# A cross-attention block and two local-attention/MLP layers in one kernel: weighted values of the local attention issued four heads at a time, groups placed anew

## The chip, the cores and the metric

The kernel runs on 1 core of one Trainium2 chip. The time is that of the whole launch in microseconds of the device; three runs of the kernel before gave a median of 3380.43 us (3379.76 to 3384.66).

## What is computed

`x` has 8 sequences of 512 tokens with 512 channels, all float32. First a cross-attention, then two layers of local attention and a gated MLP:

```
x = x + xattn(layernorm(x), ctx, mask)     # 16 heads of 32, 77 keys, masked, softmax
x = x + ffn(layernorm(x))                  # two layers:
    h = shift_token(x)                     # second half of the channels one token late
    q, k, v = split(h @ wqkv)              # 8 heads of 64
    q, k = rotary_xpos(l2norm(q) * qs, l2norm(k) * ksc)
    sim = 8 * q @ k.T   within 256 tokens, causal;  o = softmax(sim) @ v
    x = x + o @ wo
    h = layernorm(shift_token(x)) * lg + lb
    a, g = split(h @ w1 + b1)              # 1365 hidden units
    x = x + (a * gelu(g)) @ w2 + b2
```

## The kernel before

Five blocks run one after the other, each with its own buffers, semaphores and instruction streams, and a barrier of all engines between them: `cross_attention_block`, then for each of the two layers `local_attention_block` and `mlp_block`. In each block a loop goes over the 8 sequences. Nothing is scheduled by a compiler: each engine's stream is written out, and semaphores tie the streams.

Large matmuls are three: `matmul3` (L21 to L23) multiplies high and low parts (hi*hi, hi*lo, lo*hi) that ScalarE (the high part, a copy rounded to `F32R`) and VectorE (the low part, a subtraction) make. Such a matmul has 512 columns; a "group" of 12 of them (K = 4 chunks) fills one PSUM bank.

**Attention blocks.** A sequence is a loop over steps `t`. Step `t` has fixed work for item `t` (local: one head of one 128-token query tile `q`, 32 items; cross: four heads, 16 items) and the groups that the table `ORDER` places there by hand: pairs of (step, label). A label with a prime belongs to the next sequence. `Th` are the transposes of the input, `q`, `k`, `v` the projections, `Tq`, `Tk` the transposes of rotated queries and keys, `Ti` that of the inverse softmax sums, `o` the output projection. All groups use two PSUM banks `gen` in turn, so a group waits until the one two places earlier has been read. In the local block TensorE does in even steps `scores` (L998, two heads side by side in 64 rows of the array each, six matmuls), then, from step 6 on, `weighted_values` (L1024, two heads side by side in 64 columns of the array each), then in each step `transposed_probs` (L1007, three steps late, whole array), then the groups:

```python
for t in range(LAST_STEP + 1):
    if t < ITEMS and t % 2 == 0: scores(n, t)
    if LAG_PV < t <= ITEMS + LAG_PV and t % 2 == 0: weighted_values(n, t - LAG_PV - 1)
    if LAG_T <= t < ITEMS + LAG_T: transposed_probs(n, t - LAG_T)
    for g, label in groups(t, after): ...
```

`scores` writes two banks `s_bank`; VectorE reads them in `lows` (L1165: mask, norm, minimum), ScalarE takes the exponentials (L1089), TensorE transposes, ScalarE (even items) and VectorE (odd, L1172) copy the result to `probT` (a ring of 4), which `weighted_values` reads. The next pair of scores waits for both `lows` of the last pair. VectorE and GpSimd rotate q and k: a product with sines (L1155, L1156, `rot_sin`), a product with cosines (L906, `rot_cos`) and a sum (L912, `turned`). `STATS_STEP`, `INVERT_STEP`, `SCALE_STEP` and `FIRST_PAIR_STEP` of the cross block place work for the softmax sums and the next sequence's first scores (L457) at steps.

**MLP block.** The hidden units go in C = 11 chunks of 128, the last of 85. `up` makes a chunk's two halves (24 matmuls into a pair of banks), ScalarE takes the gelu (L1519), VectorE the product `u` (L1585), ScalarE and VectorE split it (L1524, L1589), and `down` (12 matmuls) of chunk c runs after `up` of chunk c + 1. Banks are handed out as "slots", two banks each, in turn. The transposes of the next sequence's normalised rows (L1450, 16, eight per slot) take two slots: one between `up` of chunk 9 and `down` of chunk 8, one before `up` of chunk 10. VectorE (L1561) brings all four 512-column tiles to `hT_later` ahead of the last chunk's gate; ScalarE and VectorE split them (L1511, L1577) for `up` of chunk 0 of the next sequence.

## Time and profile before

| what | us |
|---|---|
| median of three runs | 3380.43 |
| the profiled execution's own time | 3380.21 |
| its span in the trace | 3378.4 |
| TensorE busy | 3271.4 (97% of the span) |
| VectorE / ScalarE / GpSimd busy | 1675.4 / 1257.4 / 991.3 |
| granted TensorE clock, mean | 0.991 |

Between the profiled execution's time and its span lie 1.8 us that the trace does not cover. A busy TensorE is not one at its peak: matmuls overlap, so what one costs is the distance from its start to the next one's start, not its duration. Where the timeline merges several, "x8" counts records; a float32 matmul that is no transpose leaves two records.

### The profile page before, as it was taken

Reading aid. Unit: us, or ns where it says so; the run is one execution under the profiler, and the core shown is the slowest. Engines: PE = TensorE matmul, PEld = TensorE weight load, DVE = VectorE, ACT = ScalarE, POOL = GpSimd, SP = SyncE. Lnnn points to the kernel's source line nnn. Section 1 sums busy time; section 2 is a strip of 40 time slices with the busy share of each in tenths; the row PEclk is TensorE's granted clock in tenths of the full one; section 3 lists DMA queues with packets and bytes.
Section 4 is the critical chain, followed back from the end, with each engine's and each line's share of the span. In section 5 each row is a group of like instructions: output and inputs, shape, how many; then the busy total and the mean of one; then the engine's idle time right before and its main releaser. Section 6 shows DMA issues by size and latency. Waiting matters only on the chain. (4 is left out here: it accounts for less than half of the span.)

```text
span 3378.4 us, 51340 instructions
## 1 busy us (share of the span) xinstructions
PE 3271.4 (97%) x18976; PEld 2591.9 (77%) x18976; DVE 1675.4 (50%) x3698; ACT 1257.4 (37%) x3132; POOL 991.3 (29%) x851
## 2 busy tenths in 40 slices
PE   7999989999999999999999999999999999999998
PEld 5777767777777778888888777777777788888887
DVE  4566657666666643333333266666666433333331
ACT  4454555555555411111111155555554111111111
POOL 2121215444444380000000054444443811011110
PEclk9999999999999999999999999999999999999999
DMA  2111121000000230000001010000002311111100
GB/s 90 62 54 55 63 88 49 28 28 26 26 26 26 60 100 32 32 32 32 32 32 49 21 46 26 26 26 26 26 26 61 100 32 32 32 32 32 32 13 13
DMA packets 105953, 136.97 MB, mean 41 GB/s; under 512 B 21994, under 2 KB 50650, under 8 KB 105708
## 3 DMA queue, kind: packets, MB, share of 16 engines
q1 hardware_dynamic: 101100, 125.29, 11.1%
q0 software_dynamic: 4608, 8.39, 1.7%
q8 instruction: 156, 2.56, 0.3%
q14 instruction: 89, 0.73, 0.1%
HBM read 83.33 MB, written 50.33 MB: 40 GB/s over the span
## 5 line engine op out<-in xcount | busy, mean ns | idle before, releaser
L1585 DVE SCALAR_TENSOR_TENSOR u_mlp<-up_mlp,b_col_shared,gelu_mlp 128x512 f32<-128x512 f32 (+1 forms) x176 | 132.1, 751 | 882.1 <-ACT gelu_mlp L1519 882.1
L21 PE MATMUL up_mlp<-hT_hi_mlp,w_hi_mlp 128*128 128x512 f32 (+1 forms) x1408 | 552.5, 392 | 10.2 <-DVEq L1570 7.4
L22 PE MATMUL up_mlp<-hT_lo_mlp,w_hi_mlp 128*128 128x512 f32 (+1 forms) x1408 | 550.4, 391 | 0.0
L23 PE MATMUL up_mlp<-hT_hi_mlp,w_lo_mlp 128*128 128x512 f32 (+1 forms) x1408 | 550.3, 391 | 0.0
L1519 ACT ACTIVATE gelu_mlp<-up_mlp,b_col_shared 128x512 f32<-128x512 f32 (+1 forms) x176 | 121.4, 690 | 1035.7 <-PE up_mlp L23 1035.6
L1089 ACT ACTIVATE early_att<-early_att,low_att 128x384 f32<-128x384 f32 (+2 forms) x512 | 273.0, 533 | 222.2 <-DVE low_att L1165 140.8
L1165 DVE CUSTOM_DVE_ANT_0 early_att<-s_bank_att,mask_att,rnorm_att 128x384 f32<-128x384 f32 (+2 forms) x512 | 244.1, 514 | 180.6 <-PE s_bank_att L998 176.7
L21 PE MATMUL gen_att<-w_hi_att,hT_hi_att 128*128 128x512 f32 x768 | 318.6, 415 | 6.5 <-DVE hT_lo_att L1133 2.9
L906 POOL TENSOR_TENSOR stage_shared<-stage_shared,tab_att 128x512 f32<-128x512 f32 x128 | 168.6, 1317 | 515.6 <-ACT stage_shared L1067 515.4
L21 PEld LDWEIGHTS up_mlp<-hT_hi_mlp,w_hi_mlp 128*128 128x128 f32 (+1 forms) x1408 | 261.0, 185 | 75.2 <-DVEq L1570 8.2
L23 PEld LDWEIGHTS up_mlp<-hT_hi_mlp,w_lo_mlp 128*128 128x128 f32 (+1 forms) x1408 | 261.0, 185 | 60.8
L22 PEld LDWEIGHTS up_mlp<-hT_lo_mlp,w_hi_mlp 128*128 128x128 f32 (+1 forms) x1408 | 261.2, 186 | 58.7
L22 PE MATMUL gen_att<-w_lo_att,hT_hi_att 128*128 128x512 f32 x768 | 302.5, 394 | 0.0
L23 PE MATMUL gen_att<-w_hi_att,hT_lo_att 128*128 128x512 f32 x768 | 302.5, 394 | 0.0
L21 PE MATMUL acc_mlp<-w_hi_mlp,u_hi_mlp 128*128 128x512 f32 (+1 forms) x704 | 277.2, 394 | 6.2 <-DVE u_lo_mlp L1589 6.2
L23 PE MATMUL acc_mlp<-w_hi_mlp,u_lo_mlp 128*128 128x512 f32 (+1 forms) x704 | 274.2, 389 | 0.0
L22 PE MATMUL acc_mlp<-w_lo_mlp,u_hi_mlp 128*128 128x512 f32 (+1 forms) x704 | 274.1, 389 | 0.0
L1007 PE MATMUL t_bank_att<-ident,early_att 128*128 128x128 f32 x1152 | 205.3, 286 | 1.0 <-ACT early_att L1089 1.0
L912 POOL TENSOR_TENSOR normal_shared<-stage_shared 128x512 f32<-128x512 f32 x128 | 168.4, 1315 | 96.2 <-DVE stage_shared L1156 93.6
L1589 DVE TENSOR_TENSOR u_lo_mlp<-u_mlp,u_hi_mlp 128x512 fp32r<-128x512 f32 (+1 forms) x176 | 129.5, 736 | 123.0 <-ACT u_hi_mlp L1524 123.0
L918 POOL TENSOR_TENSOR rnorm_att<-sumsq_att,minus_half 128x16 f32<-128x16 f32 x64 | 187.2, 2924 | 5.3
L1024 PE MATMUL o_bank_att<-early_att,v_att 128*64 128x128 f32 x2304 | 182.3, 284 | 1.0 <-DVE early_att L1172 1.0
(178 smaller groups left out, 6132.0 us busy)
## 6 DMA issues: line engine op xcount, KB each, us to landing
stage_shared<-in_L_ffn_w_dram SPq DMA_DIRECT2D x60, 256.0 KB, 3.5
x_cross<-in_x_dram SPq DMA_DIRECT2D x8, 1024.0 KB, 5.8
out_dram<-x_cross SPq DMA_DIRECT2D x32, 256.0 KB, 2.0
z<-z_cross SPq DMA_DIRECT2D x32, 256.0 KB, 2.0
rows_shared<-z SPq DMA_DIRECT2D x8, 1024.0 KB, 5.8
z_att<-z SPq DMA_DIRECT2D x8, 1024.0 KB, 5.4
y<-rows_shared SPq DMA_DIRECT2D x32, 256.0 KB, 2.0
y<-z_att SPq DMA_DIRECT2D x32, 256.0 KB, 2.0
```

What stands on the lines that cost most here:

```text
L21: pe.matmul(out, lhs_hi, rhs_hi, start=first, stop=False)
L22: pe.matmul(out, lhs_hi, rhs_lo, start=False, stop=False)
L23: return pe.matmul(out, lhs_lo, rhs_hi, start=False, stop=last)
L906: pool.tensor_tensor(rot_cos[:, m, :].rearrange("p (h d) -> p h d", d=DH), raw[:, m, :].rearrange("p (h d) -> p h d", d=DH), tab[:, 2 * m, ...
L912: pool.tensor_tensor(turned[:, j % 2, m, :], rot_cos[:, m, :], rot_sin[:, m, :], ALU.add)\
L918: pool.tensor_tensor(rnorm[:, j, :], sumsq[:, j % 2, :], minus_half[:, :], ALU.pow).then_inc(rnorm_done, 1)
L1007: mm = pe.transpose(t_bank[i % 2][:, b * P:(b + 1) * P], prob[:, i % 4, b * P:(b + 1) * P], ident[:, :])
L1024: mm = pe.matmul(o_bank[q % 2][e * DH:(e + 1) * DH, m * P:(m + 1) * P], v[:, q + 1 - blocks + b, (2 * m + e) * DH:(2 * m + e + 1) * DH], p ...
L1089: act.activation(prob[:, i % 4, 0:N], score[:, i % 4, 0:N], ACT.Exp, bias=low[:, i % 4:i % 4 + 1], scale=-1.0, accum_out=total[:, q % 2, h ...
L1165: dve.tensor_tensor_reduce(score[:, i % 4, 0:N], s_bank[i % 2][:, 0:N], mask[:, KEYS - N:KEYS], rnorm[:, q, h:h + 1], 3e38, ALU.add, ALU.m ...
L1585: dve.scalar_tensor_tensor(out=u[0:r, :], in0=bank[pair_of(p, place(c, last))][0:r, :], scalar=b1_col[0:r, 0, c:c + 1], in1=gelu[0:r, :], ...
L1589: dve.tensor_tensor(u_lo[0:r, b, :], u[0:r, :], u_hi[0:r, b, :].bitcast(FP32), ALU.subtract)\
```

## The change

In the local block the weighted values of two pairs of heads are issued together in every fourth step; `probT` becomes a ring of 8. The ring's room comes from `score`, `prob`, `probT`, `scales` sharing one buffer, from `rot_cos` going (the cosine product is written to `turned`, and the sine product is added to it in place), and from `inverse` and `oT` moving to the shared stage. Both `ORDER` tables and four step tables of the cross block are rewritten. In the MLP the second slot of transposes comes behind the last `up`, and VectorE takes its half behind the last gate. Each attention and MLP block's ScalarE stream begins with an activation of one column, and in the local block one weight's high part is made after two transposes' copies instead of ahead of them.

```diff
-    ORDER = [(1, "C0'"), (1, "C1'"), (3, "K0'"), (5, "V0'"), (9, "Th0'"), (9, "Ti0"), (10, "Th1'"),
-             (10, "Th2'"), (12, "Ti1"), (13, "Th3'"), (14, "o0"), (16, "q0'"), (17, "Ti2"), (19, "q1'"),
-             (19, "Ti3"), (20, "q2'"), (23, "o1"), (23, "o2"), (25, "q3'"), (29, "o3")]
+             (10, "Th2'"), (12, "Ti1"), (13, "Th3'"), (14, "o0"), (14, "q0'"), (17, "Ti2"), (19, "q1'"),
+             (19, "Ti3"), (20, "q2'"), (23, "o1"), (23, "o2"), (25, "o3"), (26, "q3'")]
-    FIRST_PAIR_STEP = 26
+    FIRST_PAIR_STEP = 27
-    INVERT_STEP = {6: 0, 10: 1, 14: 2, 18: 3}
-    SCALE_STEP = {10: 0, 15: 1, 19: 2, 23: 3}
+    INVERT_STEP = {6: 0, 10: 1, 14: 2, 17: 3}
+    SCALE_STEP = {10: 0, 14: 1, 19: 2, 23: 3}
...
+            act.activation(prob[:, 3, 0, 0:1], ident[:, 0:1], ACT.Exp)
...
-    ORDER = [(0, "Tq1"), (1, "q2"), (3, "v2"), (3, "Tk1"), (5, "k2"), (6, "Tq2"), (7, "q3"), (9, "k3"),
-             (10, "Tk2"), (10, "v3"), (13, "Ti0"), (16, "Tq3"), (18, "Tk3"), (18, "o0"), (21, "Ti1"),
-             (22, "Th0'"), (22, "Th1'"), (24, "Th2'"), (24, "Th3'"), (26, "q0'"), (27, "o1"), (29, "k0'"),
-             (30, "Ti2"), (31, "Tq0'"), (33, "q1'"), (34, "Ti3"), (35, "v0'"), (35, "Tk0'"), (36, "k1'"),
-             (37, "v1'"), (41, "o2"), (41, "o3")]
+    ORDER = [(0, "Tq1"), (1, "q2"), (2, "v2"), (3, "Tk1"), (5, "k2"), (7, "q3"), (8, "Tq2"), (9, "k3"),
+             (11, "Tk2"), (11, "v3"), (14, "Ti0"), (16, "Tq3"), (18, "Tk3"), (19, "o0"), (21, "Ti1"),
+             (22, "Th0'"), (22, "Th1'"), (24, "Th2'"), (25, "Th3'"), (27, "q0'"), (27, "o1"), (29, "k0'"),
+             (30, "Ti2"), (31, "Tq0'"), (33, "q1'"), (33, "v0'"), (35, "Ti3"), (36, "Tk0'"), (36, "k1'"),
+             (40, "v1'"), (41, "o2"), (41, "o3")]
...
-        early = sb("early", [P, 12 * KEYS])
+        early = sb("early", [P, 16 * KEYS])
...
+        probT = early[:, 8 * KEYS:16 * KEYS].rearrange("p (i n) -> p i n", i=8)
...
-                    pool.tensor_tensor(rot_cos[:, m, :].rearrange("p (h d) -> p h d", d=DH),
+                    pool.tensor_tensor(turned[:, j % 2, m, :].rearrange("p (h d) -> p h d", d=DH),
...
-                    pool.tensor_tensor(turned[:, j % 2, m, :], rot_cos[:, m, :], rot_sin[:, m, :], ALU.add)\
+                    pool.tensor_tensor(turned[:, j % 2, m, :], turned[:, j % 2, m, :], rot_sin[:, m, :], ALU.add)\
...
-                    if LAG_PV < t <= ITEMS + LAG_PV and t % 2 == 0:
+                    if LAG_PV < t - 2 <= ITEMS + LAG_PV and t % 4 == 0:
+                        weighted_values(n, t - LAG_PV - 3)
                         weighted_values(n, t - LAG_PV - 1)
...
+            act.activation(inverseT[:, 0:1], ident[:, 0:1], ACT.Exp)
...
-                if label == "Th0":
+                if label == "Th2":
                     high_part(1)
...
-            return c if c < C - 1 or last else c + 2
+            return c if c < C - 1 or last else c + 1
...
-                    if c == C - 1 and after:
-                        transposes(n + 1, n * SLOTS + (C + 1), C - 1, p, (1,))
                     up(n, p, c, after == 0)
                     if c == C - 2 and after:
                         transposes(n + 1, n * SLOTS + (C + 1), C - 1, p, (0,))
+                    if c == C - 1 and after:
+                        transposes(n + 1, n * SLOTS + (C + 1), C - 1, p, (1,))
...
+            act.activation(gelu[:, 0:1], ident[:, 0:1], ACT.Gelu)
...
-                        transposed(n + 1, n * SLOTS + (C + 1), C - 1, p, hT_later)
+                        transposed(n + 1, n * SLOTS + (C + 1), C - 1, p, hT_later, (0,))
                     gated(n, p, c, after == 0)
+                    if c == C - 1 and after:
+                        transposed(n + 1, n * SLOTS + (C + 1), C - 1, p, hT_later, (1,))
```

How the order of TensorE moves, at steps 22 to 24 of the local block's loop, first before. `s_bank` are scores, `o_bank` the weighted values, `t_bank` the transposed probabilities, `gen_att<-ident,z_att` the groups `Th`; a row stands for equal instructions that follow each other.

```order
L998 MATMUL s_bank_att<-kT_hi_att,qT_hi_att 128x384 x2
L998 MATMUL s_bank_att<-kT_lo_att,qT_hi_att 128x384 x2
L998 MATMUL s_bank_att<-kT_hi_att,qT_lo_att 128x384 x2
L1024 MATMUL o_bank_att<-early_att,v_att 64x128 x6
L1007 MATMUL t_bank_att<-ident,early_att 128x128 x3
L955 MATMUL gen_att<-ident,z_att 128x128 x8
L1007 MATMUL t_bank_att<-ident,early_att 128x128 x3
```

The same steps and the next score pair in the change:

```order
L1001 MATMUL s_bank_att<-kT_hi_att,qT_lo_att 128x384 x2
L1010 MATMUL t_bank_att<-ident,early_att 128x128 x3
L958 MATMUL gen_att<-ident,z_att 128x128 x8
L1010 MATMUL t_bank_att<-ident,early_att 128x128 x3
L1001 MATMUL s_bank_att<-kT_hi_att,qT_hi_att 128x384 x2
L1001 MATMUL s_bank_att<-kT_lo_att,qT_hi_att 128x384 x2
L1001 MATMUL s_bank_att<-kT_hi_att,qT_lo_att 128x384 x2
L1027 MATMUL o_bank_att<-early_att,v_att 64x128 x12
```

Step 22 has lost its weighted values, and step 24 has two pairs of heads in one row. Over both layers TensorE's order has 256 rows of weighted values before and 128 now, with as many instructions.

ScalarE at the start of the second layer's attention block, in the change (in the first layer's the same rows stand without the table load; before, `w_hi_att<-stage_shared` came ahead of all, and a table load stood ahead of the first exponential):

```order
L1114 ACT_TABLE_LOAD
L1114 ACTIVATE inverseT_att<-ident 128x1
L1066 ACTIVATE hT_hi_att<-gen_att 128x512 x2
L1118 ACTIVATE w_hi_att<-stage_shared 128x2048
L1066 ACTIVATE hT_hi_att<-gen_att 128x511 x2
```

The load of the exponentials' table has moved to the block's first instruction, and the weight stands behind the first two copies.

## Rows read from the trace of the kernel before

**Rows 1.** Page, busy time of TensorE: us (share) xinstructions.
```profile
PE 3271.4 (97%) x18976; PEld 2591.9 (77%) x18976; DVE 1675.4 (50%) x3698; ACT 1257.4 (37%) x3132; POOL 991.3 (29%) x851
```

**Rows 2.** Busy by stretch, first attention block: stretch, length, PE, PEld, DVE, ACT, POOL, PEclk, DMA.
```profile
507.60:1183.40 675.80, 662.27 (x4544) 516.08 (x4544) 443.81 (x1112) 362.18 (x963) 318.99 (x236) 0.99 0.10 34
```

**Rows 3.** TensorE's waits, attention loop, 560 to 1160: total us, times, longest.
```profile
PE s_bank_att L998 <- DVE low_att L1165: 0.6, 1, 0.6
```

**Rows 4.** TensorE's waits, first MLP, 1243 to 1944 (later rows left out).
```profile
PE acc_mlp L21 <- DVE u_lo_mlp L1589: 3.4, 9, 1.1
```

**Rows 5.** TensorE's waits, cross block's loop, 60 to 440.
```profile
PE gen_cross L412 <- DVE hT_lo_cross L600: 7.7, 7, 1.1
PE gen_cross L418 <- DVE x_cross L612: 3.9, 6, 0.7
PE s_bank_cross L457 <- ACT prob_cross L539: 3.5, 7, 0.7
```

**Rows 6.** TensorE's timeline, steps 12 to 16: start, us until its last ends, form, records.
```profile
728.24 0.44 PE L1024 MATMUL o_bank_att<-early_att,v_att 128*64 128x128 f32 x4
728.61 0.66 PE L1007 MATMUL t_bank_att<-ident,early_att 128*128 128x128 f32 x4
729.10 0.60 PE L976 MATMUL gen_att<-ident,inverse_att 128*128 128x128 f32 x4
729.63 0.39 PE L998 MATMUL s_bank_att<-kT_hi_att,qT_hi_att 64*128 64x256 f32 x2
...
730.18 0.66 PE L1024 MATMUL o_bank_att<-early_att,v_att 128*64 128x128 f32 x8
730.76 0.66 PE L1007 MATMUL t_bank_att<-ident,early_att 128*128 128x128 f32 x4
731.46 0.44 PE L998 MATMUL s_bank_att<-kT_hi_att,qT_hi_att 64*128 64x384 f32 x2
```

**Rows 7.** VectorE's timeline, end of the second `lows` of that pair.
```profile
731.24 0.08 DVE L1165 DVE_READ_ACCUMULATOR2_ANT low_att<- 128x1 f32 x1
```

**Rows 8.** TensorE's timeline, MLP, around the last chunk's `down`.
```profile
1376.46 0.39 PE L22 MATMUL acc_mlp<-w_lo_mlp,u_hi_mlp 128*128 128x512 f32 x1
1376.69 0.39 PE L23 MATMUL acc_mlp<-w_hi_mlp,u_lo_mlp 128*128 128x512 f32 x1
1377.34 0.50 PE L21 MATMUL acc_mlp<-w_hi_mlp,u_hi_mlp 85*128 85x512 f32 x1 [0.26 <-DVE u_lo_mlp L1589]
1377.67 0.40 PE L22 MATMUL acc_mlp<-w_lo_mlp,u_hi_mlp 85*128 85x512 f32 x1
```

**Rows 9.** VectorE's timeline there: transposes brought out, then low parts.
```profile
1366.91 3.18 DVE L1561 TENSOR_SCALAR stage_shared<-up_mlp,g_col_shared,b_col_shared 128x512 f32<-128x512 f32 x4
...
1377.21 2.49 DVE L1577 TENSOR_TENSOR hT_lo_mlp<-stage_shared,hT_hi_mlp 128x512 fp32r<-128x512 f32 x4
```

**Rows 10.** ScalarE's timeline there: the high parts.
```profile
1376.47 2.18 ACT L1511 ACTIVATE hT_hi_mlp<-stage_shared 128x512 fp32r<-128x512 f32 x4
```

**Rows 11.** ScalarE's timeline, second attention block: its start, and its first exponential.
```profile
1936.96 1.91 ACT L1113 ACTIVATE w_hi_att<-stage_shared 128x2048 fp32r<-128x2048 f32 x1 [7.80 <-SPq L838]
1938.78 1.10 ACT L1062 ACTIVATE hT_hi_att<-gen_att 128x512 fp32r<-128x512 f32 x2
...
1971.62 1.28 ACT L1089 ACT_TABLE_LOAD   x1 [4.08 <-DVE low_att L1165]
1972.91 0.40 ACT L1089 ACTIVATE early_att<-early_att,low_att 128x128 f32<-128x128 f32 x1
```

**Rows 12.** Busy time by stretch, steps 2 and 3 of sequence 0, first and second layer.
```profile
541.57:546.55 4.98, 4.19 (x24) 3.22 (x25) 4.07 (x8) 3.36 (x13) 4.72 (x3) 1.00 0.00 2
1971.87:1979.71 7.84, 5.84 (x23) 4.34 (x24) 3.24 (x8) 4.62 (x14) 5.85 (x4) 0.78 0.01 3
```

**Rows 13.** ScalarE's timeline, first MLP: first copy of the block, and first gelu.
```profile
1185.18 1.45 ACT L1504 ACTIVATE hT_hi_mlp<-up_mlp,b_col_shared,g_col_shared 128x512 fp32r<-128x512 f32 x2 [9.98 <-PE up_mlp L1450]
...
1199.54 0.69 ACT L1519 ACTIVATE gelu_mlp<-up_mlp,b_col_shared 128x512 f32<-128x512 f32 x1 [2.37 <-PE up_mlp L23]
```

More of the change, by code:

```diff
@@ L1443, in transposes @@
                 for t in slots:
-                    if not isinstance(before, int) or before + t > 1:
-                        pe.wait_ge(slot_free, before + (t - 1))
+                    if i:
+                        pe.wait_ge(slot_free, before + (2 * t - 1))
                     for k in (2 * t, 2 * t + 1):
```

33 lines of the change are left out of this document (17 added, 16 removed).

## The prediction

> **What bounds the kernel now.** I read the busy times first. TensorE is busy for 97% of the span and no other engine for more than 50% [rows 1]; in an attention block it is busy 662.27 of 675.80 us while VectorE has 443.81 and GpSimd 318.99 [rows 2]. So time can leave in two ways only: TensorE's idle 107 us (3378.4 - 3271.4), or spacing between matmuls that is counted as busy. The waits of TensorE show how small the first is inside the loops. In 600 us of the attention loop one wait of 0.6 us stands [rows 3]; in the MLP 9 waits for the low part of `u`, 3.4 us [rows 4]; in the cross loop about 15 us over some seven sequences, of three kinds [rows 5]. The rest of the idle time is at the five block starts. The second way is to be seen in the timeline only. The reader is to look there at the distances between starts: the array's shape is written in each row (64\*128 for scores, 128\*64 for weighted values, 128\*128 for all else).
>
> **Weighted values in every fourth step.** A run of weighted values with 4 records reaches from 728.24 to 728.61, 0.37 us; one with 8 from 730.18 to 730.76, 0.58 us [rows 6]. So 4 records cost 0.21 us, and a run has 0.16 us that doesn't depend on its length. Both neighbours of such a run use another shape, so I take the 0.16 us for the change of shape. The order shows 256 runs before and 128 now with the same instructions: 128 x 0.16 = 20.5 us less. Bounds: nothing, if the fixed part belongs to each pair of heads and not to the run; and 128 x 0.37 can't be reached, as the records stay, so 0.16 per run is nearly the top. One run of each sequence, in step 34, stood among whole-array work with no scores beside it; without it two changes of shape go, not one. I add 14 x 0.15 = 2.1 us for it (by the same 0.16). The other moves in the table change neighbours of one shape; taken as 0, between -2 and +2 us.
>
> **What the lighter steps give back.** Scores may follow scores only when VectorE has read both banks. The pairs at 729.63 and 731.46 are 1.83 us apart [rows 6], and the second read ends at 731.32 [rows 7], 0.14 us ahead of the second pair: this is the floor for 256 columns. In that interval (step 14) TensorE had 0.55 (scores, 729.63 to 730.18) + 0.58 + about 0.59 us (four transposes with the way out) = 1.72, so it idled 0.11. Now the run is gone and `Ti0` has come: 0.55 + 0.49 + 0.53 (728.61 to 729.10 to 729.63) = 1.57, which idles 0.26. In step 12 `Ti0` has gone and the run has 8 records: 1.72, 0.11 idle. Together 0.26 us more idle per sequence, x 16 = 4.2 us given back. The other intervals without a run hold either 12 matmuls or eight transposes of a `Th` pair and last longer than the floor. The bound below is that some of them idle too (a rival, below); above, nothing given back.
>
> Attention loops: -20.5 - 2.1 + 4.2 = -18.4 us. Ring of 8, `rot_cos` gone and the product summed in place: the same instructions on GpSimd, which waits for the same `Tk` as before and is busy 319 of 676 us [rows 2]; cost 0. If an addition in place took 10% longer, the chain to `Tk` would be late, and it has two groups of 12 matmuls ahead of it in the table. `inverse` and `oT` in the stage: 0.
>
> **MLP.** From 1376.69 to 1377.34 are 0.65 us where the pitch is 0.23 (1376.46 to 1376.69), and the next is 0.33 instead of 0.23 [rows 8]: the last `down` waits 0.42 + 0.10 = 0.52 us for `u_lo`. Eight transposes (0.98 us by twice the 0.49 of four [rows 6]) now stand between the last `up` and `down` of chunk 9. The last `down` is then reached at 1376.92 + 0.98 = 1377.90, and `u_lo` is there at 1377.34. The 0.52 us goes in the 7 sequences per layer that have a successor: 14 x 0.52 = 7.3 us. What comes late next: VectorE brings out the second half only behind its gate, 1.6 us (half of 3.18 [rows 9]), to 1378.9; ScalarE's first high part is at 1379.5 (2.18 for four [rows 10]), VectorE's first low part at 1380.2. TensorE comes to chunk 0 at 1377.90 + 12 x 0.23 = 1380.7: 0.4 us to spare, and the following parts come every 0.62 us where TensorE takes 0.69 for three matmuls. Nothing given back; bound: half of the 7.3.
>
> **First instruction of ScalarE.** In the second attention block the load of 1.28 us stood ahead of the first exponential [rows 11], and TensorE waited behind it. Steps 2 and 3 there took 7.84 us against 4.98 for the same work in the first layer, at a granted clock of 0.78 against 1.00 [rows 12]. So it cost 2.86 us: 1.28 for the load, 1.58 for half clock in what followed. The load now goes at 1936.96, and the weight's part (1.91 us) behind the first copies. Load plus a small activation, about 1.5 us, stands ahead of these copies, less than the 1.91 [rows 11]: -0.4; in the first layer no load is needed and the copies wait for the transposes alone, -0.3. I take -2.9 and -0.7 us; bounds -1.3 (the half clock stays) and -4. In the MLP ScalarE idled 9.98 us ahead of its first copy, and the first gelu waited 2.37 us for TensorE [rows 13]: the load is hidden at either place, 0. If its cover were gone it would cost 1.28 x 2.
>
> The Trainium skill, "ScalarE: Activation LUTs", section What ACT_TABLE_LOAD costs, adds a drain of 1.38 us to the load. The exponential starts 0.01 us behind the load [rows 11], so the trace shows none. By the page the copies at each MLP start would be late by about 1 us, and the sum would be some 1 to 2 us higher.
>
> **Cross block.** With `o3` ahead of `q3'` the wait for `x_cross` (0.65 each [rows 5]) has nothing to wait for. But the first exponentials of the next sequence then lie directly behind the last scores, where 12 matmuls used to cover them, and scores of item 2 wait for those. I expect nearly an exchange, 0.2 us gained per sequence: -1.5 us. Bounds: all 3.9 us kept, or 3.9 lost. The 1.1 us wait at `Th` and the one for `prob` [rows 5] are left as they are; `q0'` merged with `o0` gives TensorE the same work. SP's stores of `o3` go out earlier, and nobody waits for them.
>
> **Sum.** -18.4 - 7.3 - 2.9 - 0.7 - 1.5 = -30.8 us on the profiled execution's 3380.2, that is 3349.4. The median is 3380.43, so both give **3349**. A measurement of this kernel tells differences over 0.2%, 6.8 us.
>
> **Rivals.**
> *More intervals reach the floor.* If two more light intervals per sequence idle 0.26 us each, 8.3 us more go: 3358. For it: VectorE has other work (an `oT` product, low parts of `Th`) just at steps 22 to 26. Against: 662 of 676 us busy [rows 2] leaves VectorE a third of its time free.
> *The fixed part isn't saved.* The 0.16 us belongs to each pair of heads (a new bank section, new weights), and merging does nothing: 3349 + 18.4 = 3368. Against: within the run of 8 each head's two blocks cost 0.21 per four records, but they belong to one pair, so the trace does not exclude it.
> The Trainium skill, "TensorEngine Tiling (Array Packing)", section Key Properties, says that a change of tiling mode drains TensorE and a change of the tile alone does not; by that rule this rival would not come about.
> *Slower: the clock falls.* In the second layer an idle of about 1 us was followed by half clock, price 1.58 us [rows 12]. If each of the two new idle points (steps 12 and 14) led to that in every sequence: 32 x 1.58 = 51 us, 3400. It decides from 20 such stretches on (30.8 / 1.58). Against: the present 0.1 us idles leave the clock at 0.99 [rows 2].
>
> The Trainium skill, "TensorE: Matmul & The Clock Gate", section on psum-queue depth-cycling, tells of a kernel whose short idles between groups made the clock fall again and again; that would be this rival.
>
> **How the numbers follow.** Forecast 0.70, more floor 0.14, nothing from merging 0.09, the clock 0.05, anything else 0.02. The likeliest case alone spans 3341 to 3356: the cross bounds (-2.4 to +5), the half clock (+1.6), half of the MLP's gain (+3.7), the neighbours (2), and the block starts, where the clock stretches fall by chance (3). With the floor rival the range goes to 3362; a fast tail goes to 3339. Faster by over 0.2% means under 3373.7: 0.70 + 0.14 + 0.09 = 0.93, less 0.01 for an unforeseen loss; within 0.2% 0.03; slower 0.05.
>
> **What would show it.** Right: 128 runs of weighted values, 16 or 24 records in 0.16 + n/4 x 0.21 us (24: about 1.45); no wait of `down` for `u_lo` in sequences with a successor; no wait for `x_cross` but a longer one for `prob` in the cross loop; steps 2 and 3 of the second layer in about 5 us at full clock; waits of scores for `lows` of 0.1 to 0.3 us at steps 14 and 16, 5 to 8 us in total. Wrong: runs of 24 taking 1.6 us; waits for `lows` over 10 us; TensorE waiting for `hT_lo_mlp` each sequence; PEclk under 0.97 in the attention loops.

## The result, and the profile after

The changed kernel takes 3366.27 us (median of 5 executions, 3365.79 to 3367.33), the one before 3380.43 in the same measurement. The ratio is 0.9952, with an interval of 0.9941 to 0.9963. So it is faster by 14 us, where 31 were forecast, and 4 us slower than the top of the range. On later chips the same kernel took 3363.76 and 3364.65 us, ratios 0.9958 and 0.9955. The expectations below reckon from 3365 or 3366 us for it.

The page's row of busy time answers to [rows 1]: TensorE has lost 23 us of busy time, yet the span shrank only from 3378.4 to 3364.5. New idle time stands against the rest.

```profile
PE 3248.3 (97%) x18976; PEld 2597.7 (77%) x18976; DVE 1679.3 (50%) x3698; ACT 1257.5 (37%) x3137; POOL 991.5 (29%) x851
```

The windows of the two attention blocks and the MLP between them (columns as in [rows 2]) show where: the first attention block got 3.7 us longer (675.80 before), and the MLP 5.8 us shorter (753.88 before).

```profile
505.45:1184.93 679.48, 658.77 (x4545) 521.29 (x4545) 445.24 (x1112) 361.89 (x964) 318.17 (x236) 0.98 0.10 33
1184.93:1933.02 748.09, 737.20 (x3296) 602.88 (x3297) 245.15 (x412) 135.98 (x211) 110.73 (x93) 0.99 0.12 40
1933.02:2608.11 675.09, 653.80 (x4544) 517.59 (x4544) 446.19 (x1112) 363.00 (x966) 317.84 (x235) 0.99 0.10 34
```

The forecast can be set beside the two traces part by part. An attention sequence is taken from its first scores to those of the next, which are the first records with 64x128 operands. In the steady loop these starts are 82.12 us apart before (703.21 to 785.33) and 81.84 after:

```profile
703.55 0.33 PE L1001 MATMUL s_bank_att<-kT_hi_att,qT_hi_att 64*128 64x128 f32 x2
...
785.39 0.33 PE L1001 MATMUL s_bank_att<-kT_hi_att,qT_hi_att 64*128 64x128 f32 x2
```

| part | forecast, us | from the two traces, us |
|---|---|---|
| cross block and what precedes it | -1.5 | -2.1 |
| starts of the attention blocks | -0.7 | +0.1 |
| sequence 0 of both layers | -5.2 | +2.7 and -3.1 |
| sequences 1 to 6 of both layers | 12 x -1.15 = -13.8 | 12 x -0.30 = -3.6 |
| last sequence to the block's end, both layers | -2.3 | +2.5 and +0.9 |
| MLP, both layers | -7.3 | -11.4 |
| sum | -30.8 | -14.0 |

Within a steady sequence, the starts of the scores divide the time by steps. Steps 10 to 16 lie between these rows, the first two before and the last two after:

```profile
723.11 0.39 PE L998 MATMUL s_bank_att<-kT_hi_att,qT_hi_att 64*128 64x256 f32 x2
...
733.79 0.44 PE L998 MATMUL s_bank_att<-kT_hi_att,qT_hi_att 64*128 64x384 f32 x2
```
```profile
723.29 0.39 PE L1001 MATMUL s_bank_att<-kT_hi_att,qT_hi_att 64*128 64x256 f32 x2
...
734.72 0.44 PE L1001 MATMUL s_bank_att<-kT_hi_att,qT_hi_att 64*128 64x384 f32 x2
```

| steps | before, us | after, us | difference | forecast |
|---|---|---|---|---|
| 0 to 8 | 19.90 | 19.74 | -0.16 | -0.16 |
| 10 to 16 | 10.69 | 11.42 | +0.73 | -0.06 |
| 18 to 28 | 27.08 | 26.67 | -0.41 | -0.48 |
| 30 to 41 | 24.47 | 24.00 | -0.47 | -0.47 |

(A row goes to the scores that follow its last step. The forecast is 0.16 us for each run that went, 0.15 for step 34 and 0.26 given back at steps 12 and 14.) Nearly the whole shortfall of a sequence lies in steps 10 to 16.

TensorE's waits in the attention loop, 560 to 1160, were one of 0.6 us before [rows 3]. Now they are:

```profile
PE s_bank_att L1001 <- DVE narrow_att L1170: 7.2, 17, 0.7
```

In the cross loop, 60 to 440, the wait for `x_cross` has gone and that for `prob` has grown from 3.5 to 8.5 us [rows 5]:

```profile
PE s_bank_cross L457 <- ACT prob_cross L539: 8.5, 13, 0.9
```

TensorE's timeline, first at steps 12 to 14 (the same place as [rows 6]), then the run of step 24. The run of 8 takes 0.59 us and the one of 24 takes 1.46 (745.47 to 746.93), as forecast. But scores that could follow at 729.5 start at 730.06:

```profile
728.27 0.66 PE L1027 MATMUL o_bank_att<-early_att,v_att 128*64 128x128 f32 x8
728.86 0.66 PE L1010 MATMUL t_bank_att<-ident,early_att 128*128 128x128 f32 x4
730.06 0.39 PE L1001 MATMUL s_bank_att<-kT_hi_att,qT_hi_att 64*128 64x256 f32 x2 [0.55 <-DVE narrow_att L1170]
...
745.47 1.53 PE L1027 MATMUL o_bank_att<-early_att,v_att 128*64 128x128 f32 x24
746.93 0.55 PE L1010 MATMUL t_bank_att<-ident,early_att 128*128 128x128 f32 x3
```

VectorE's timeline ahead of that point. The scores of step 12 were complete by about 728.3. VectorE reads them at 729.12, because k3's two sine products (L1160, L1161) took 1.42 and 1.51 us and the low part of `Tk2` (L1144) came after them:

```profile
725.74 1.42 DVE L1160 TENSOR_TENSOR stage_shared<-stage_shared,tab_att 128x256 f32<-128x256 f32 x1
727.09 1.51 DVE L1161 TENSOR_TENSOR stage_shared<-stage_shared,tab_att 128x256 f32<-128x256 f32 x1
728.52 0.68 DVE L1144 TENSOR_TENSOR kT_lo_att<-gen_att,kT_hi_att 128x512 fp32r<-128x512 f32 x1
729.12 0.47 DVE L1170 CUSTOM_DVE_ANT_0 early_att<-s_bank_att,mask_att,rnorm_att 128x256 f32<-128x256 f32 x1
```

GpSimd's timeline beside it, with a sum and a product:

```profile
723.22 1.05 POOL L925 TENSOR_TENSOR normal_shared<-normal_shared,rnorm_att 128x512 f32<-128x512 f32 x1
724.22 1.29 POOL L909 TENSOR_TENSOR normal_shared<-stage_shared,tab_att 128x512 f32<-128x512 f32 x1
725.59 1.29 POOL L915 TENSOR_TENSOR normal_shared<-normal_shared,stage_shared 128x512 f32<-128x512 f32 x1
726.84 1.48 POOL L909 TENSOR_TENSOR normal_shared<-stage_shared,tab_att 128x512 f32<-128x512 f32 x1
```

Each product ends 0.28 us after the GpSimd instruction that was running when it began: 727.16 after 726.88, and 728.60 after 728.32. The Trainium skill, "SBUF — State Buffer", section Who interferes with whom, says that a VectorE instruction with two inputs in SBUF and a GpSimd one that reads SBUF contend for a port pair held as an exclusive lock, so that the later one waits. The ends right behind GpSimd's fit that in the main, though 0.28 us is less than the 0.41 us that such a product takes alone (below).

The MLP. The transposes of the second half now stand behind the last `up`, and the next `down` has no wait:

```profile
1373.67 0.38 PE L1455 MATMUL up_mlp<-ident,normal_shared 128*128 128x128 f32 x2
...
1374.46 0.48 PE L21 MATMUL acc_mlp<-w_hi_mlp,u_hi_mlp 128*128 128x512 f32 x1
...
1377.28 0.40 PE L21 MATMUL acc_mlp<-w_hi_mlp,u_hi_mlp 85*128 85x512 f32 x1
...
1468.90 0.40 PE L21 MATMUL acc_mlp<-w_hi_mlp,u_hi_mlp 85*128 85x512 f32 x1
```

The sequence has a period of 91.62 us now (1377.28 to 1468.90). Before, the twelve periods lay between 92.37 and 92.54, 92.44 on average. That is 0.82 us for each sequence with a successor, and not 0.52. The other 0.3 lie where the transposes stood before. There eight of them took 1.01 us, and the 24 `up` matmuls behind them 5.67 us, 236 ns each:

```profile
1367.48 1.03 PE L1450 MATMUL up_mlp<-ident,normal_shared 128*128 128x128 f32 x8
1368.49 0.47 PE L21 MATMUL up_mlp<-hT_hi_mlp,w_hi_mlp 128*85 128x512 f32 x1
...
1374.16 0.40 PE L21 MATMUL acc_mlp<-w_hi_mlp,u_hi_mlp 128*128 128x512 f32 x1
```

Now the same 24 start at 1368.22 directly behind `down` matmuls and end at 1373.67, 227 ns each, and the eight transposes take 0.79 us. Together 0.44 us, of which about 0.1 comes back as slower starts behind.

### The profile page after: what moved, and what is told of

Same layout as the page of the kernel before. It is cut to its first block and busy times, and to the rows that moved or that the text cites. A ratio compares the mean times of both kernels' runs of the same rounds, so it can differ in the third digit from the quotient of the medians.

```text
span 3364.5 us, 51350 instructions
## 1 busy us (share of the span) xinstructions
PE 3248.3 (97%) x18976; PEld 2597.7 (77%) x18976; DVE 1679.3 (50%) x3698; ACT 1257.5 (37%) x3137; POOL 991.5 (29%) x851
## 5 line engine op out<-in xcount | busy, mean ns | idle before, releaser
L1093 ACT ACTIVATE early_att<-early_att,narrow_att 128x384 f32<-128x384 f32 (+2 forms) x512 | 272.9, 533 | 265.7 <-DVE narrow_att L1170 199.3
L909 POOL TENSOR_TENSOR normal_shared<-stage_shared,tab_att 128x512 f32<-128x512 f32 x128 | 168.8, 1319 | 450.5 <-ACT stage_shared L1071 450.4
L915 POOL TENSOR_TENSOR normal_shared<-normal_shared,stage_shared 128x512 f32<-128x512 f32 x128 | 168.3, 1315 | 159.2 <-DVE stage_shared L1161 157.7
L1529 ACT ACTIVATE u_hi_mlp<-u_mlp 128x512 fp32r<-128x512 f32 (+1 forms) x176 | 111.3, 632 | 167.9 <-DVE u_mlp L1591 167.9
```

The lines of the kernel that those rows point to most:

```text
L909: pool.tensor_tensor(turned[:, j % 2, m, :].rearrange("p (h d) -> p h d", d=DH), raw[:, m, :].rearrange("p (h d) -> p h d", d=DH), tab[:, ...
L915: pool.tensor_tensor(turned[:, j % 2, m, :], turned[:, j % 2, m, :], rot_sin[:, m, :], ALU.add)\
L1093: act.activation(prob[:, i % 4, 0:N], score[:, i % 4, 0:N], ACT.Exp, bias=low[:, i % 4:i % 4 + 1], scale=-1.0, accum_out=total[:, q % 2, h ...
```

## The experiments

There were sixteen runs of fourteen kernels, the changed one among them. Each was compared with the kernel before on its own chip; a ratio stands with its interval.

### What merging is worth, and what the places are worth

**unmerged**: only the runs are undone, the eight slots and all tables are kept.

```diff
-                    if LAG_PV < t - 2 <= ITEMS + LAG_PV and t % 4 == 0:
-                        weighted_values(n, t - LAG_PV - 3)
+                    if LAG_PV < t <= ITEMS + LAG_PV and t % 2 == 0:
                         weighted_values(n, t - LAG_PV - 1)
```

> The changed kernel with one thing undone: a run of weighted values for one pair of heads in every second step, as before (ring of eight, table and all else as changed). Theory (each run costs about 0.16 us that merging saves, 128 runs): 3366 + 128 x 0.16 = 3386 us, less what the floor at light steps gave back (up to 4), so 3382 to 3387. Rival (the fixed part belongs to the pair of heads, merging saved nothing): 3366 us within 2.

Measured: 3381.52 us, ratio 1.0004 (0.9995 to 1.0013), no faster than the kernel before. The steady period is 83.10 us, and 83.10 - 81.84 = 1.26 us for 8 runs. That this is 8 x 0.16 is in part luck. Where nothing waits, each merged pair of runs does save 0.15 to 0.16 us: steps 18 and 20 together 7.79 us here and 7.63 merged, 22 and 24 6.41 and 6.26, 26 and 28 12.93 and 12.78. But in steps 10 to 16 the merged kernel is 0.14 us slower (11.42 to 11.28), and in steps 30 to 41 it gains 0.82, of which 0.31 is a wait (below). The total is just below the expected stretch, since the last sequences of this kernel are on average 1 us shorter than those of the changed one. Its first scores of two successive sequences, and its waits, 560 to 1160:

```profile
703.32 0.33 PE L1001 MATMUL s_bank_att<-kT_hi_att,qT_hi_att 64*128 64x128 f32 x2
...
786.42 0.33 PE L1001 MATMUL s_bank_att<-kT_hi_att,qT_hi_att 64*128 64x128 f32 x2
```
```profile
PE s_bank_att L1001 <- DVE narrow_att L1169: 4.7, 9, 0.6
PE o_bank_att L1027 <- DVE early_att L1176: 2.1, 7, 0.3
```

The same trace shows what the forecast lacked. Against the 82.13 of before, the new places alone cost 0.97 us a sequence: 0.55 for `lows` between the scores of steps 12 and 14, and 0.31 for the copies ahead of the run of step 36, once each in every sequence.

**old_local_order**: the table of the local attention as before, all else as changed.

> The changed kernel with the table of the local attention as before; merged runs, ring, MLP, cross table kept. Theory (the loss of the attention loops is the new places of Tk2, Ti0 and Tq2, whose work on VectorE comes late at step 12): interval of step 10 back from 4.43 to about 4.2 us, steps 12 and 14 together from 4.22 to about 4.0, so 0.4 us per sequence x 16, 3360 us. Rival (VectorE is late at steps 10 to 14 wherever the groups stand, for the merged runs took the cover away): steps 12 and 14 together 4.2, step 10 4.4, 3366 us. Second rival (the new places of Ti3 and v0' hold the gain of step 34): slower than 3366, by up to 2 us.

Measured: 3375.05 us, ratio 0.9986 (0.9977 to 0.9995), slower than the changed kernel by some 10 us. My theory fell. The sums of steps 12 and 14 came out as expected (4.01 instead of 4.22), but steps 6 and 8 got 0.20 us longer (8.50 instead of 8.30) and steps 30 to 41 0.80 us, 24.80 instead of 24.00. There `v0'` waits 0.2 us for ScalarE's copy, and the four transposes of `Ti3` ahead of it take 0.83 us, where those of `Ti2` take 0.44. The second rival was right in kind; it allowed 2 us above 3366, and it was 9. Waits, 560 to 1160:

```profile
PE gen_att L21 <- ACT stage_shared L1071: 1.4, 7, 0.2
```

So neither half of the change in the attention does well alone. The steady periods are:

| | runs of one pair | runs of two pairs |
|---|---|---|
| places of before | 82.13 | 82.65 |
| new places | 83.10 | 81.84 |

The two parts of the change depend on each other: what a cheaper run saves ahead of a point where TensorE meets another engine is waited for at that point, unless the places fit.

**mlp_only**: the kernel before with the changed MLP (`place`, `transposes`, `transposed` and the order of the last chunk), without the first gelu.

> The kernel before with the changed MLP alone (second half of the next sequence's transposes behind the last up; no first gelu ahead). Theory from the traces (period of a sequence 92.45 to 91.62, so 0.83 x 14): 3380.4 - 11.5 = 3369 us. Rival (my term of 0.52 per sequence was right and the rest is something else of the changed kernel): 3380.4 - 7.3 = 3373 us.

Measured: 3367.95 us, ratio 0.9962 (0.9950 to 0.9975), 12.2 us less than before, period 91.62. So the MLP alone makes most of what the whole change gains.

**old_cross**: the cross block's table and step numbers of before.

> The changed kernel with the cross block's table and step numbers of before. Theory (the cross loop's period is the same with either, 58.94 and 58.97 us, and 1.8 us are gained ahead of the loop and in its last sequence): cross block from 497.5 to about 499.3 us, 3365 + 1.8 = 3367 us. Rival (start and end gained from the early exponential): cross block stays at 497.5 us, 3365 us.

Measured: 3369.99 us, ratio 0.9965 (0.9952 to 0.9977). The cross block took 500.6 us in its profile against 497.5 to 497.9 in three of the changed kernel. The two other traces with the old table (before, mlp_only) have 499.3 and 499.9. Its starts of `K0'` are 58.9 to 59.2 us apart but for one of 59.7, those of the changed kernel 59.0 to 59.2. So the loop gains nothing beyond that one sequence, and about 2 us lie at the block's two ends. The interval of the ratio overlaps that of the changed kernel, so the total doesn't show it by itself.

### Why VectorE is late at step 12

**k3_sines_cut**: VectorE leaves out nearly all of k3's sine products.

```diff
-                dve.tensor_tensor(by_sin[:, :, 0:R], rows[:, :, R:DH], sin[:, :, 0:R].to_broadcast([P, HEADS, R]), ALU.mult)
-                dve.tensor_tensor(by_sin[:, :, R:DH], rows[:, :, 0:R], sin[:, :, R:DH].to_broadcast([P, HEADS, R]), ALU.mult)\
+                if not (kind == "k" and j == 3):
+                    dve.tensor_tensor(by_sin[:, :, 0:R], rows[:, :, R:DH], sin[:, :, 0:R].to_broadcast([P, HEADS, R]), ALU.mult)
+                half = 1 if kind == "k" and j == 3 else R
+                dve.tensor_tensor(by_sin[:, :, R:R + half], rows[:, :, 0:half], sin[:, :, R:R + half].to_broadcast([P, HEADS, half]), ALU.mult)\
```

> A measurement, not a version: the changed kernel in which VectorE leaves out k3's sine products in the local attention but for one column of each head (so k3's turned rows are incomplete). Theory (the waits of scores for lows at steps 12 and 14, 0.54 and 0.24 us per sequence, come from these two products of 1.4 and 1.5 us, slow beside GpSimd's sums): waits fall to about 0.1 each, steps 12 and 14 together from 4.22 to at most 3.75 us, 3365 - 16 x 0.5 = 3357 us. Rival (the limit is the round of scores, reads and scores itself): the waits stay within 0.1 us, 3365 us.

Measured: 3354.63 us, ratio 0.9923 (0.9910 to 0.9935). The wait at step 12 has gone altogether. Step 12 is 1.79 us long, step 14 still 1.88 with its wait of 0.24, together 3.67. Period 81.27. What is left at step 14 is the round of scores, reads and scores itself.

**tile3_gpsimd_cut**: the other side of the same meeting. VectorE's products are whole, GpSimd's cosine products and sums for tile 3 are cut.

```diff
...
+                    w = 1 if j == 3 else DH
+                    pool.tensor_tensor(turned[:, j % 2, m, :].rearrange("p (h d) -> p h d", d=DH)[:, :, 0:w],
+                                       raw[:, m, :].rearrange("p (h d) -> p h d", d=DH)[:, :, 0:w],
+                                       tab[:, 2 * m, j, 0:w].unsqueeze(1).to_broadcast([P, HEADS, w]), ALU.mult)\
...
+                    w = HEADS if j == 3 else D
+                    pool.tensor_tensor(turned[:, j % 2, m, 0:w], turned[:, j % 2, m, 0:w], rot_sin[:, m, 0:w], ALU.add)\
```

> A measurement, not a version: the changed kernel in which GpSimd's cosine products and sums for tile 3 cover one column of each head, or 8 columns, instead of all (so the turned rows of tile 3 are incomplete); VectorE's sine products stay whole. Theory (VectorE's two products for k3 take 1.4 and 1.5 us because GpSimd's sum and product run at the same time): they take 0.41 us each, the wait at step 12 goes, steps 12 and 14 together 3.67 us, 3365 - 16 x 0.55 = 3356 us. Rival (they are slow by their own operands): still 1.4 and 1.5 us, 3365 us.

Measured: 3354.84 us, ratio 0.9927 (0.9914 to 0.9939), the same gain, with VectorE's work untouched. Its rows of the two products in the attention loop of the first layer (min/median/max of their duration, in ns):

```profile
L1162 DVE TENSOR_TENSOR stage_shared<-stage_shared,tab_att x57: 414/419/1106, 561.5 to 1130.8; 128x256 f32<-128x256 f32 x57
L1163 DVE TENSOR_TENSOR stage_shared<-stage_shared,tab_att x57: 410/416/421, 561.8 to 1131.1; 128x256 f32<-128x256 f32 x57
```

and the same of the changed kernel:

```profile
L1160 DVE TENSOR_TENSOR stage_shared<-stage_shared,tab_att x57: 411/737/1424, 561.8 to 1135.0; 128x256 f32<-128x256 f32 x57
L1161 DVE TENSOR_TENSOR stage_shared<-stage_shared,tab_att x57: 409/415/1511, 563.2 to 1136.4; 128x256 f32<-128x256 f32 x57
```

So the products are not slow by themselves; they stand behind GpSimd. Both were slow in the kernel before too:

```profile
725.55 1.18 DVE L1155 TENSOR_TENSOR stage_shared<-stage_shared,tab_att 128x256 f32<-128x256 f32 x1
726.65 1.51 DVE L1156 TENSOR_TENSOR stage_shared<-stage_shared,tab_att 128x256 f32<-128x256 f32 x1
```

There `Ti0` and a run stood in step 12, and TensorE came to its next scores at 729.63, 0.07 us after VectorE's reads had ended (729.56): it just did not have to wait.

**tk2_behind_lows**: one instruction of VectorE is moved, the low part of `Tk2`, from ahead of the reads of step 12 to behind them. No place in the table changes.

```diff
                         lows(n, t + 1)
+                    if t == 12:
+                        for g, label in groups(11, after):
+                            if label == "Tk2":
+                                dve.wait_ge(gen_done, made(n, g))
+                                consume(label, n, p, g)
...
-                        if label[0] not in "qkv":
+                        if label[0] not in "qkv" and label != "Tk2":
```

> The changed kernel with one instruction of VectorE moved: the low part of Tk2 behind the two reads of the scores of step 12 instead of ahead of them. Theory: the reads start 0.5 us earlier, the wait at step 12 falls from 0.54 to about 0.1 us, and the low part fills VectorE's idle 0.56 us ahead of the reads of step 14; 3365 - 16 x 0.43 = 3358 us. Rival (the low part only makes the reads of step 14 late in turn): step 12 gains 0.4 and step 14 loses as much, 3365 us.

Measured: 3356.52 us, ratio 0.9931 (0.9918 to 0.9943), and a period of 81.41 us, 0.43 less, as expected. Step 12 fell from 2.34 to 1.79 us. Step 14 went from 1.88 to 2.02: there transposes now wait 0.4 us for exponentials, in place of scores for `lows`.

**old_tk2_ti0**: `Tk2`, `v3` and `Ti0` at steps 10, 10 and 13, all other places new.

> The changed kernel with Tk2, v3 and Ti0 alone at their steps of before (10, 10, 13). Theory (the new places of these three cost the merged loop 0.2 us, the other new places pay 0.8 us): steps 12 and 14 together 4.01 us instead of 4.22, period 81.63, 3365 - 3 = 3362 us, which is still 5 us above the kernel with the low part behind the reads. Rival (old places give VectorE's work no better stand as soon as the rest is new): period 81.84, 3365 us.

Measured: 3362.70 us, ratio 0.9948 (0.9936 to 0.9961); but the steady period is 81.84, as in the rival. Steps 12 and 14 gained 0.22 (4.00), and step 10 lost 0.22 (4.65), for `Tk2` now comes before GpSimd has scaled k2. The difference of 2 us in the median is less than one long half-clock stretch makes (7.95 against 5.08 us, below). Of the waits, 560 to 1180, this one is new:

```profile
PE gen_att L975 <- POOL normal_shared L925: 1.7, 7, 0.2
```

That wait for GpSimd is in the changed kernel as well, where the profile doesn't name it. Three transposes at step 10 last 0.57 us there (they take 0.38 elsewhere), and `Tk2` starts at 724.41, 0.14 us after the scaling has ended (723.22 + 1.05):

```profile
723.84 0.55 PE L1010 MATMUL t_bank_att<-ident,early_att 128*128 128x128 f32 x3
724.41 0.63 PE L975 MATMUL gen_att<-ident,normal_shared 128*128 128x128 f32 x4
```

**v3_ahead_of_tk2**: in the best version (below) the two groups of step 11 change places.

> A version: low part behind the reads, normalising late, v2 at step 3, and in step 11 the group v3 ahead of Tk2. Theory (in the changed kernel Tk2 waits some 0.2 us for GpSimd's scaling of k2, seen as 0.57 us for three transposes that take 0.38 elsewhere): interval of step 10 from 4.43 to about 4.23 us, 3352.4 - 3 = 3349 us. Rival (ScalarE and VectorE are late with Tk2's copies in turn, and the wait shows at Ti0 or at step 14): 3352 us or more.

Measured: 3353.23 us, ratio 0.9918 (0.9905 to 0.9932). Step 10 did fall to 4.24 us. Of these 0.19 us, 0.13 came back as a wait at step 12 (1.92 instead of 1.79), and the period is 81.38 against 81.42. So curing the wait for GpSimd is nearly worthless as long as VectorE is late behind it; the rival had seen this.

### The ends of the blocks, and the first exponential

**after_again** and **after_third**: the changed kernel, unedited.

> The changed kernel again, for the half-clock stretches of its attention blocks. Theory (they follow from the order of the work): 6.8 us at half clock from about 540 us on in the first attention layer and 3.4 us at about 1172, as in the first profile; 3366 us. Rival (they fall by chance): other places or lengths.

> The changed kernel once more, beside the next. Theory: 3365 us; first sequence of each attention block 84.3, 85.3 or 87.1 us, by how long the clock is halved behind the block's start (0, 3.4 or 6.8 us).

Measured: 3363.76 and 3364.65 us. **no_first_activations** and **no_first_again** are one kernel: the changed one without the three early activations and with the weight's high part ahead of the first copies again.

```diff
-            act.activation(prob[:, 3, 0, 0:1], ident[:, 0:1], ACT.Exp)
...
-            act.activation(inverseT[:, 0:1], ident[:, 0:1], ACT.Exp)
...
-                if label == "Th2":
+                if label == "Th0":
                     high_part(1)
...
-            act.activation(gelu[:, 0:1], ident[:, 0:1], ACT.Gelu)
```

> The changed kernel without the three early activations that load tables ahead, and with the weight's high part ahead of the first copies again. Theory (only the load's own 1.28 us counts, and where the clock is halved near it is chance): second attention block about 1.3 us longer up to the end of its first sequence, first one 0.3: 3365 + 2 = 3367 us. Rival (my term: load and half clock belong together, 2.9 + 0.7): 3369 us. Second rival (it was hidden): 3365 us.

> Without the three early activations once more, on the same chip. Theory (the load costs about its own length, once, in the second attention block): 1.3 to 2 us above the kernel beside it. Rival (load and half clock belong together): 3.6 us above it or more.

Measured: 3369.01 us, ratio 0.9961 (0.9947 to 0.9975), and 3368.73 us, ratio 0.9964 (0.9951 to 0.9976). On the chip that the last one shared with after_third it is 4.1 us slower, so both times my theory (1.3 to 2 us) was too low. The windows of steps 2 and 3 of sequence 0 tell why; columns as in [rows 12]. The changed kernel, first and second layer:

```profile
539.50:547.45 7.95, 6.90 (x25) 5.30 (x25) 4.17 (x8) 3.30 (x12) 5.98 (x4) 0.57 0.00 1
1967.63:1972.71 5.08, 4.03 (x23) 3.19 (x23) 4.17 (x8) 2.92 (x10) 4.73 (x3) 1.00 0.02 5
```

no_first_again, first and second layer, and its ScalarE's load there:

```profile
540.91:545.80 4.89, 4.07 (x24) 3.19 (x23) 4.17 (x8) 2.69 (x9) 4.48 (x3) 1.00 0.01 2
1965.35:1974.03 8.68, 6.35 (x23) 4.89 (x23) 3.23 (x8) 4.29 (x11) 5.84 (x4) 0.61 0.01 3
```
```profile
1965.10 1.28 ACT L1092 ACT_TABLE_LOAD   x1 [4.01 <-DVE narrow_att L1168]
1966.39 0.40 ACT L1092 ACTIVATE early_att<-early_att,narrow_att 128x128 f32<-128x128 f32 x1
```

With a load in the chain TensorE waits 2.3 us at this place and 1.05 without. In the second layer of the two profiles with the load the granted clock was halved behind it both times (8.76 and 8.68 us), as it was for a shorter time in the kernel before (7.84) and in mlp_only (7.62). Without the load it came and went: 7.95 and 5.08 us in the first profile of the changed kernel, 7.97 and 7.92 in the second, 6.46 and 5.11 in the third. So sequence 0 takes 84.3, 85.3 to 85.7, or 87.1 us by how long the half clock lasts (0, 3.4 or 6.8 us), in either layer and with the same work. Over all eighteen traces, steps 2 and 3 of the second layer met half clock in 4 of 4 with the load and in 6 of 14 without it; in the first layer, where no load stands there, in 9 of 18. So the half clock does not need the load. That the load makes it likelier is possible, but four traces don't show it. The three activations and the place of the weight were not tried apart, but both kernels take 28.7 to 29.4 us from a block's start to its first scores, so no gain of the weight's place can be seen.

**edge_places**: `v2` back to step 3, and `Ti3` to step 36, behind the run.

```diff
-(2, "v2")
+(3, "v2")
...
-(35, "Ti3")
+(36, "Ti3")
```

> The changed kernel with two groups of the local table placed again: v2 at step 3 (as before) and Ti3 at step 36, behind the run of weighted values. Theory (the new places cost 2.7 us in the first sequence of the first layer through a wait of 1.05 us followed by half clock, and 2.5 and 0.9 us at the two block ends through Ti3's wait of 1.4 us for inverse): first sequence of the first layer from 87.2 to 84.5 us, from first scores of the last sequence to the block's end from 72.0 and 70.5 to about 69.5; 3365 - 2.7 - 2.5 - 1.0 = 3359 us, and the loop's periods stay at 81.8. Rival (half clock falls in the first sequence whatever stands at step 2): only Ti3's waits go, 3362 us.

Measured: 3374.41 us, ratio 0.9978 (0.9969 to 0.9988), slower by 9 us. The steady period rose to 82.50, all of it in steps 30 to 41 (24.67 instead of 24.00): `Ti3` and `Tk0'` now follow each other directly behind the run, and the projection behind them waits for ScalarE to bring `Ti3` out (of the waits, 560 to 1160, this one is new):

```profile
PE gen_att L21 <- ACT inverseT_att L1079: 1.7, 7, 0.2
```

I had costed the place for the last sequence and not for the other seven. And in the last one the theory fell as well: the wait of `Ti3` went, but the run of step 36 now waited 1.1 us for VectorE's copies, and both block ends took 70.5 us, not 69.5. That `v2`'s place is worth nothing in the loop did show: steps 2 and 4 together 7.58 or 7.59 us. Nor does its place keep the half clock away: steps 2 and 3 of the first layer took 6.46 us at a granted clock of 0.74. The last sequence's wait for `Ti3` is this, in the changed kernel, 1160 to 1172:

```profile
PE gen_att L979 <- DVE stage_shared L1203: 1.4, 1, 1.4
```

It is 0.6 us before and in unmerged, and 1.4 us in old_local_order. So merging brings it and not the new place. The likely reason, from the order of the steps: the run of step 34 that used to stand ahead of `Ti3` is gone, and the next sequence's groups, which cover it in the loop, don't exist in the last one.

**low_and_normalise** takes that wait from VectorE's side, in the last sequence only, with the low part of `Tk2` behind the reads as well.

```diff
-    NORMALISE_AHEAD = {33: 0, 35: 1, 37: 2, 39: 3}
+    NORMALISE_AHEAD = {36: 0, 37: 1, 38: 2, 39: 3}
```

> A version: the low part of Tk2 behind the reads of step 12, and in the last sequence of an attention block VectorE's normalising for the next block moved from steps 33 to 39 to steps 36 to 39, behind inverse for Ti3. Theory (Ti3's wait of 1.41 us holds the 0.64 us of two normalising instructions): that wait falls to about 0.8 us in both layers, 3356.5 - 1.3 = 3355 us. Rival (the wait is set by the exponentials of the last items): 3356.5 us.

Measured: 3353.56 us, ratio 0.9925 (0.9912 to 0.9937). `Ti3`'s wait fell to 0.8 us, and both block ends take 69.4 us, less than the 69.6 of before.

**low_normalise_v2** has `v2` at step 3 as well.

> The version with v2 at step 3 as before as well. Theory (in the loop v2's step is worth nothing, in the first sequence it changes the wait ahead of it from 1.05 to 0.8 us and no more, for where the clock is halved there is chance): loop periods 81.4, 3355 us. Rival (the new place of v2 brings the half clock of the first layer's first sequence): no half clock behind 537 us, first sequence 84.5 us, 3352 us.

Measured: 3352.44 us, ratio 0.9922 (0.9908 to 0.9935), the fastest median, though its interval is that of its neighbours. Its profile has no half clock between 517 and 1174 us, and sequence 0 takes 83.8 us in both layers. The place of `v2` doesn't do it: old_tk2_ti0's second layer and both layers of old_cross had no half clock there with `v2` at step 2, and edge_places and v3_ahead_of_tk2 had it with `v2` at step 3. VectorE's timeline at step 12, with the low part behind the reads, and the waits of TensorE, 560 to 1160:

```profile
724.78 0.48 DVE L1170 CUSTOM_DVE_ANT_0 early_att<-s_bank_att,mask_att,rnorm_att 128x256 f32<-128x256 f32 x1
...
725.60 0.68 DVE L1144 TENSOR_TENSOR kT_lo_att<-gen_att,kT_hi_att 128x512 fp32r<-128x512 f32 x1
...
726.57 0.48 DVE L1170 CUSTOM_DVE_ANT_0 early_att<-s_bank_att,mask_att,rnorm_att 128x256 f32<-128x256 f32 x1
```
```profile
PE t_bank_att L1010 <- ACT early_att L1093: 3.2, 8, 0.4
PE s_bank_att L1001 <- DVE narrow_att L1170: 0.7, 1, 0.7
```

## Why the prediction was wrong, step by step

The forecast was 16.8 us too good by the table of parts: 10.2 in the steady attention sequences, 4.8 in the first and 5.7 in the last ones, 0.8 at the starts, less 4.1 by which the MLP and 0.6 by which the cross block did better. The step that weighs most is what the lighter steps give back: forecast at 0.26 us a sequence and 4.2 in all, measured at 1.05 a sequence, the 0.19 of step 10 below among it (steps 10 to 16 became 0.73 longer where two runs fewer should have taken 0.32 away).

**What bounds the kernel**: right. TensorE's records and the time between them are the whole of it, and gains and losses were all found there.

**Weighted values in every fourth step**: right. A merged pair saves 0.15 to 0.16 us wherever nothing waits, and the stretch with step 34 lost 0.47 us, two runs and the extra 0.15. Runs of 24 take 1.46 us, forecast 1.45. This rules out the rival by which the fixed part belongs to the pair of heads; that its 3368 us (by its own sum, 3349 + 18.4, rather 3367) lies nearest to the measured time is chance. The Trainium skill, "TensorEngine Tiling (Array Packing)", section Key Properties, cited for that rival, says that a change of mode drains TensorE; the 0.16 us agrees with it.

**"The other moves in the table change neighbours of one shape; taken as 0, between -2 and +2 us"**: this step failed. In unmerged the new places cost 0.97 us a sequence, 15 us in 16, over seven times the bound of 2 us. With merged runs the sign turns, to -0.81 against the places of before. The places and the runs can't be summed as two terms, since each decides whether TensorE reaches a meeting point early.

**What the lighter steps give back**: the floor itself was right. With VectorE or GpSimd relieved, steps 12 and 14 take 3.67 us, twice the 1.83 of the forecast. What I missed is that VectorE was not free to read when the scores of step 12 came: 4.22 us, 0.55 more per sequence, 9 us in all. Waits for `lows` came to 14.1 us in the two steady loops (7.2 and 6.9), over the 10 us that I had named as a sign of being wrong. The slow products stood in the trace of before; I took only the reads from VectorE's timeline [rows 7] and reasoned from its busy share that it had room.

**"The chain to Tk ... has two groups of 12 matmuls ahead of it", cost 0**: missed by 0.19 us per sequence at step 10, 3 us. The sums in place were innocent: they take 1.29 us as before. TensorE became faster and GpSimd's chain did not. The experiment (v3_ahead_of_tk2) showed that curing it gives only 0.04 us, so it isn't a loss of its own as long as VectorE is late behind it.

These two make 0.74 of the 0.86 us that each steady sequence fell short. Of the rest, 0.05 is a further loss in steps 10 to 16 and 0.07 lies in steps 18 to 28; their cause stays open.

**Last sequences**: no term of mine. By the same gain as the others they should have lost 1.15 us each and got 0.9 to 2.5 longer, mostly by `Ti3`'s wait (0.6 to 1.4 us) and by half clock behind it (3.4 us long at 1172 us in the first profile).

**First instruction of ScalarE**: 2.9 us in the second attention block was 3.1 in the first profile (0.3 of it the gain of any sequence), and no_first_again lost 3.6 in the same sequence. But in the first layer the half clock appeared without a load and made the sequence 2.7 us longer than before, and in after_again it did so in both layers. I had booked a stretch of half clock as the load's doing on one profile of each. As an average it is worth less than 2.9: the three profiles of the changed kernel have 84.3, 87.1 and 84.3 us for the second layer's sequence 0, where that of before has 87.4. The 0.7 us at the block starts was not there. The drain of 1.38 us that the Trainium skill ("ScalarE: Activation LUTs", section What ACT_TABLE_LOAD costs) adds to a load was not seen here either: 1965.10 + 1.28 is 1966.38, and the exponential starts at 1966.39.

**MLP**: right in mechanism, too small in size: 0.82 per sequence instead of 0.52. The wait went, nothing came back at chunk 0, and the wider spacing behind eight transposes ahead of `up` went with it. That was readable before, in the 236 ns behind 1368.49.

**Cross block**: the expected exchange took place, `x_cross` for `prob`; the net gain, 2.1 us against 1.5, lies at the block's ends and not in the loop.

**Rivals**: more intervals at the floor was the right direction with the wrong cause (late reads by an engine held up by a third). The falling clock didn't come: waits of 0.55 and 0.24 us in each sequence left PEclk at 0.98 and 0.99 in the windows above. The case that the Trainium skill tells, "TensorE: Matmul & The Clock Gate", section on psum-queue depth-cycling, did not arise here: behind such waits no trace shows a fallen clock from sequence to sequence.

## What to carry to other kernels

Time saved on the bounding engine is paid out only up to the next point where it meets another one, so for each such point read when the other engine gets there, with its own waits, and not how busy it is on average. Look for instructions that take several times their usual length beside another engine: they are hidden while the cover lasts and are the first thing that a faster bounding engine uncovers. Here moving one such engine's instruction behind the reads, without touching TensorE's order, gave 8 us, and with the last sequence's normalising moved too the kernel came to 3352 to 3354 us, 0.992 of the one before.

## What the runs showed of the hardware

- VectorE's product of 128x256 with both inputs in SBUF takes 0.41 us alone, and up to 1.51 us beside GpSimd's products or sums; GpSimd's own went from 1.29 to 1.48.
- A run of weighted values (shape 128\*64 between other shapes) has a fixed part of about 0.16 us: 0.37, 0.58 and 1.46 us for 4, 8 and 24 records. Two runs put together save it once.
- Eight whole-array transposes ahead of 24 matmuls of shape 128\*85 left these at 236 ns each for all 24; behind a `down` they took 227.
- The half clock behind a wait of about 1 us came in some executions and not in others of the same kernel, at the same place (in the first sequence of the second layer in 6 of 14 traces), and lasted 3.4 or 6.8 us when it came.
